# First layer of a two-layer graph network: the gates between the row gathers are placed anew

### What does this kernel compute?

```python
xl = (x @ W_lin.T).reshape(N, H, C)
ef = (edge_attr @ W_edge.T).reshape(-1, H, C)
x_j = xl[src]                      # the gathers of this document
x_i = xl[dst]
alpha = (x_i * att_src).sum(-1) + (x_j * att_dst).sum(-1) + (ef * att_edge).sum(-1)
alpha = leaky_relu(alpha, 0.2)
e = exp(alpha - segment_max(alpha, dst)[dst])
alpha = e / (segment_sum(e, dst)[dst] + 1e-16)
out = segment_sum(x_j * alpha[..., None], dst) + bias + x
out = elu(layernorm(out) * gamma + beta)
x = layernorm(x + out)             # then q, k and v are made of it for the second layer
```

### What does the change do?

The gates move. Before: one gate every four tiles from tile 8 on (and at tile 0); from tile 24 to 68 the k-th of them waits for the k-th group's copy, which gives four gathers a group; tile 72 waits for the turned sums, tile 92 for the turned x1, tile 0 for q's copy. After: tiles 20 to 26 follow the first message, tiles 27, 34, 41, 48 and 55 wait for the copies of groups 2, 4, 6, 8 and 10, tile 62 waits for the turned sums and tile 82 for q's copy; tiles 0 and 92 have no gate.

```diff
         def follow(t, s):
 
-            if t == 0:
-                wait_here(pool, q_part_copied, s, pool_gate)
-            elif t < 16:
+            if t in (8, 12):
                 wait_here(pool, dve_to_pe, STEPS * s - STEPS + (2 if t == 8 else 4), pool_gate)
             elif t == 16:
                 wait_here(pool, shifted, s, pool_gate)
             elif t == 20:
                 wait_here(pool, msg_made, s * CHUNK_GROUPS - CHUNK_GROUPS + 1, pool_gate)
-            elif t < 72:
-                wait_here(pool, sum_rows_copied, s * CHUNK_GROUPS - CHUNK_GROUPS + (t - 20) // 4, pool_gate)
-            elif t == 72:
+            elif 20 < t < 62 and (t - 20) % 7 == 0:
+                wait_here(pool, sum_rows_copied, s * CHUNK_GROUPS - CHUNK_GROUPS + 2 * (t - 20) // 7, pool_gate)
+            elif t == 62:
                 wait_here(pool, fin_turned, s, pool_gate)
-            elif t == 92:
-                wait_here(pool, x1_turned, s, pool_gate)
+            elif t == 82:
+                wait_here(pool, q_part_copied, s + 1, pool_gate)
 
         def chunk(h, nth, s, tiles, before, following, first=False):
...
             for t in range(tiles):
-                if (t == 0 or t >= 8) and t % 4 == 0 and not first:
+                if not first:
                     follow(t, s)
```

### What did one profiled run look like?

The page is one execution under the profiler, slowest core; times in us unless marked ns, Lnnn a source line. Parts: engine busy times, 40 slices in busy tenths (PEclk is TensorE's granted clock), DMA queues, the critical chain, the costliest instruction groups (busy, mean ns, idle before and its releaser), DMA issues.

```text
span 4955.5 us, 47561 instructions
## 1 busy us (share of the span) xinstructions
PE 2046.0 (41%) x10492; PEld 1687.8 (34%) x10492; DVE 2685.2 (54%) x5080; ACT 246.5 (5%) x611; POOL 3082.5 (62%) x3263
## 2 busy tenths in 40 slices
PE   2344545444454444445433334343433343434343
PEld 1223333323333333233323333333333333333333
DVE  2344454444455444445455666666666666666666
ACT  1000000000000000000010000000000000000000
POOL 6566666666666666666616666666666666666665
PEclk6566666666666666666665555555555555555555
DMA  6333343333334333334326566666666665655564
GB/s 150 100 100 107 108 116 104 107 102 102 109 108 115 104 105 99 103 103 117 103 86 192 181 186 188 188 185 185 187 185 187 190 184 185 194 180 183 185 191 138
DMA packets 373132, 711.23 MB, mean 144 GB/s; under 512 B 129320, under 2 KB 216664, under 8 KB 372824
## 3 DMA queue, kind: packets, MB, share of 16 engines
q0 software_dynamic: 130160, 326.22, 24.5%
q1 hardware_dynamic: 197896, 354.70, 22.6%
q10 hardware_dynamic: 45024, 29.80, 2.0%
HBM read 682.29 MB, written 28.15 MB: 143 GB/s over the span
## 4 chain that ended last, share of the span: by engine, by line
issue 30%; another core or an unknown queue 26%; POOL 20%; DVE 9%; PE 7%; DVEq 3%; DMA 2%; ACT 2%; SPq 1%; POOLq 0%; ACTq 0%
POOL ring L1274 17%; POOL ring L556 3%; PE psum L662 2%; PE psum L1313 1%; DVE psum L1429 1%; DVE ring L1427 1%; DMA ring<-kv_table,den_cols 1%; DVE psum L1424 1%; DVEq L1425 1%; ACT work L767 1%; PE psum L669 1%; DVEq L1410 0%; DVE ring L1438 0%; SPq L516 0%
## 5 line engine op out<-in xcount | busy, mean ns | idle before, releaser
L556 POOL DMA_INDIRECT ring<-x_table,idx x1612 | 1526.1, 947 | 927.7 <-issue 475.3
L1274 POOL DMA_INDIRECT ring<-kv_table,den_cols x1516 | 1439.5, 950 | 775.7 <-issue 430.5
L1313 PE MATMUL psum<-work,ring 128*128 128x42 f32 x3232 | 735.4, 420 | 1424.1 <-DVE ring L1438 950.2
L1313 PEld LDWEIGHTS psum<-work,ring 128*128 128x128 f32 x3232 | 704.5, 330 | 1479.8 <-DVE ring L1438 984.1
L662 PE MATMUL psum<-work 128*42 128x132 f32 x3232 | 601.6, 363 | 42.6 <-issue 34.4
L662 PEld LDWEIGHTS psum<-work 128*42 128x42 f32 x3232 | 492.3, 160 | 118.7 <-issue 47.8
L1424 DVE TENSOR_TENSOR psum<-psum,ring 128x1024 f32<-128x1024 f32 x202 | 248.0, 1228 | 302.0 <-issue 191.0
L1414 DVE TENSOR_TENSOR work<-dst_all,psum 126x1024 bf16<-126x1024 int32 x202 | 246.7, 1221 | 273.8 <-remote 177.7
L864 DVE TENSOR_TENSOR work<-dst_all,psum 126x1024 bf16<-126x1024 int32 x204 | 249.2, 1221 | 168.3 <-DMA dst_all<-dst_row_dram 92.9
L976 DVE TENSOR_TENSOR sumT<-sumT,psum 128x42 f32 x202 | 40.2, 199 | 542.9 <-PE psum L670 505.6
L1427 DVE TENSOR_TENSOR ring<-psum,ring 128x1024 f32<-128x1024 f32 x202 | 247.4, 1225 | 19.5 <-issue 8.2
(11 more groups left out here) (200 smaller groups left out, 2021.3 us busy)
## 6 DMA issues: line engine op xcount, KB each, us to landing
dst_all<-dst_row_dram SPq DMA_DIRECT2D x406, 512.0 KB
ring<-ea_dram SPq DMA_DIRECT2D x202, 512.0 KB
ring<-x_table,idx POOLq DMA_INDIRECT x1612
ring<-kv_table,den_cols POOLq DMA_INDIRECT x1516
ea_pair<-ea_turned_dram SPq DMA_DIRECT2D x102, 128.0 KB
kv_table<-work ACTq DMA_DIRECT2D x17, 512.0 KB
q_table<-work ACTq DMA_DIRECT2D x17, 384.0 KB
ring<-q_table SPq DMA_DIRECT2D x202, 31.5 KB
```

Of the source, the lines that this page charges most:

```text
L556: pool.indirect_dma_start(x_rows[:, h * CHUNK_TILES + t, :], None, k["x_table"], bass.IndirectOffsetOnAxis(idx[h][:, t:t + 1], 0))\
L1274: pool.indirect_dma_start(kv[j][:, t, :], None, k["kv_table"], bass.IndirectOffsetOnAxis(index[:, tile:tile + 1], 0))\
L1313: last = pe.matmul(sum_ps[j % 2], message[j % 2][:, t, :], onehot[j][:, t, :], start=t == 0, stop=t == GROUP - 1)
```

### How long did it take before?

| | |
|---|---|
| time, median of 3 | 4956.82 us |
| the profiled execution: its time / its span | 4957.9 / 4955.5 us |
| VectorE / TensorE / GpSimd / ScalarE busy | 54% / 41% / 62% / 5% of the span |
| gathers of the first layer, L556 | 1612, 1526.1 us busy, 947 ns each |
| GpSimd idle before them | 927.7 us |
| TensorE's granted clock | 0.574 |

### Faster or slower?

New time over old: 1.0277, so slower.

The changed kernel takes 5096.05 us (median of 8 runs, 5086.16 to 5107.35) against 4956.39 us for the kernel before in the same comparison: ratio 1.0277, 95% interval 1.0257 to 1.0296, so 140 us slower. The profiled execution has a span of 5084.5 us. All of the difference lies in the first layer: the last `fin_turned` matmul starts at 2687.1 us instead of 2548.6.

What follows compares the result with a forecast made beforehand. The prediction took GpSimd's gathers and pauses as the bound: 12.5 + 2.5 - 7.5 = 7.5 us a chunk, times 16 gated chunks, 120 us slower, from 4957 to about 5075 us, range 4900 to 5260.

Steps and rivals of the forecast that it cites:

- GpSimd's gathers and pauses bound the time around the change: Loop over groups and finishing: GpSimd sets the time, 1.25 us a gather; a pair costs 8 x 1.25 + 2.5 = 12.5 us.
- Six gathers leave the loop, and that gives back 7.5 us a chunk: Loop over groups: one gather fewer in each of six pairs saves 6 x 1.25 = 7.5 us a chunk, if pauses stay.
- ways in which it may be worse: Loop's start and end: waiting for second copies may lengthen the pause; GpSimd idles during groups 11, 12 and turning; unsized.
- Ten more gathers and the gate at q cost 15 us a chunk: Before VectorE's L891 and L901: ten more gathers add 12.5 us a chunk, the pause at q's copy about 2.5 us.
- the gate at q may drain what holds this scan: Finishing: the gate at q's copy may drain what holds VectorE's L901, which waits 11.84 us; a better case, gain unsized.
- the forecast's own rule: Per chunk: 1.25 us for each gather added or removed, plus about 2.5 us for the gate at q; times 16 chunks.
- With seven gathers the copies are no longer held, and the kernel gets faster: Loop's six pairs: pauses go, 6 x 2.5 = 15 us a chunk, ending at 4835 us; faster by over 0.3% had chance 0.22.

### Why the time went up as forecast, and why not for the forecast's reasons

**The main cause.** GpSimd's gathers, one every 1.25 us, fill the first layer together with the pauses at the gates, and the change made the pauses longer: the idle time before the gathers rose from 927.7 to 1075.9 us, by 148, and the time by 140 (ratio 1.0277). The pauses grew because of where the bursts of gathers (gathers without a pause between two gates) now stand in the loop over the 12 groups of a chunk. The groups go in pairs, and ScalarE copies the sums of each. A burst used to follow the first copy of every pair; now it follows the second, and the last one follows copy 10. Two places pay for it. At the loop's end nothing is left for the time of copies 11 and 12 and the turning: 9.7 us of standing a chunk instead of 2.6. Spreading the same 42 gathers so that a burst follows copy 12 as well brought the ratio from 1.0277 to 1.0106. At the loop's start the pause lasts over two copies in a row: 9.7 us instead of 2.6. That and the rest of the phase is the remaining 1.1%: the same kernel with its bursts after the first copies took 0.9997 of the time before, though it has the change's 54 gathers beside finishing and maxima and its gate at q's copy. With the bursts turned to the second copies and nothing else changed, the kernel before took 1.0240; there the second long pause stood at the gate for the turned x1 and not at the loop's end.

**"GpSimd's gathers and pauses bound the time around the change": held.** With ten gathers of each chunk moved out of the loop and nothing else done, the loop became 12.1 us shorter (83.3 to 71.2) and the stretch outside it 13.0 us longer (62.2 to 75.2), where ten gathers are 12.5 us: both follow the number of gathers. The idle time before the gathers goes with the ratio only roughly: 927.7 us at 1, 934.9 at 0.9989, 958.2 at 0.9997, 1002.7 at 1.0106, 1021.5 at 1.0224, 1046.9 at 1.0240 and 1075.9 at 1.0277. Each is from one execution, and 958.2 and 1002.7 are from another chip, where the kernel before was not profiled.

**"Six gathers leave the loop, and that gives back 7.5 us a chunk": this step failed, in two ways.** First, the count: the loop has 42 gathers instead of 52, so ten leave it and not six (six bursts of eight became five of seven, and seven instead of four follow the first message). The ten that the forecast added elsewhere are the same ten, and 12.5 us against 12.5 us is nothing, as the kernel with these gathers moved and nothing else showed (0.9989). Second, the pauses: each pair did get shorter, from 12.53 to 11.14 us, with the pause of 2.7 us kept, but the first pause and the last took 7 us each. The forecast named both as ways in which it may be worse and put nothing for them into the sum. The loop thus takes 82.0 us instead of 83.3, 1.3 us less and not 7.5.

**"Ten more gathers and the gate at q cost 15 us a chunk": too much.** The ten gathers do take 12.5 us there. The gate pauses GpSimd for 4.7 us rather than 2.5 (70.2 us over 15), but it lets VectorE's first scan of the maxima start 1.01 us after its engine is free instead of 11.84, and the pause of 6 us at tile 8 is gone from all chunks but the first, with those at tiles 0 and 12. Outside the loop the chunk grew by 10.6 us. That way was named in the forecast (the gate at q may drain what holds this scan) and left out of the sum. The gate is no gain for that: without it the changed kernel had 1.0224 against 1.0277, since the loop's first pause halves then, 77.1 us over all chunks against 154.9.

**The sum.** 10.6 - 1.3 = 9.3 us a chunk against 15 - 7.5 = 7.5: two misses of opposite sign, and so 5096 us where 5075 was forecast. That the two lie so near each other is luck. With the right count the forecast's own rule would have given 12.5 + 2.5 - 12.5 = 2.5 us a chunk, about 4997 us. By pauses, the 9.3 us are 7.1 for the loop's first and 7.2 for its last, 4.4 for the gate at q, less 3.4 within the loop (one pause fewer) and 6.9 at tiles 0, 8, 12 and 92, and about 1 us of small gaps. Nor was the forecast's picture of the cause right, that gathers moved beside the finishing cost more there than the loop returns.

**"With seven gathers the copies are no longer held, and the kernel gets faster": did not happen.** The pauses within the loop went from 2.85 to 2.72 us. Even six gathers a burst leave 2.55 us. Only with no gathers in the loop did the holds go, at 8.5 us a pair; seven gathers and no pause would be 8.75.

### What carries over to other kernels?

When one engine's queue of work paces two stretches, the amount moved from one to the other is nearly free, and the sum of the engine's pauses is what a change must be judged by: list them gate by gate, the first and the last of a loop above all, before and after. Count the moved work at both ends: what one stretch gets, the other gives. A gate belongs right behind the event that is late anyway, so that the burst covers the next late one; one step further on, the engine waits for two in a row where it enters the loop, and the last events of the loop need a burst too. A pause that frees others has to be counted with the distance to the next place where they are held. A long wait of an engine that does not set the time costs nothing: VectorE waited 263.5 us for the rows in a kernel that took 0.9997 of the time before, and 263.6 us in the one that took 1.0277.

### What did the runs show of the hardware?

Some signals from TensorE came late at ScalarE or VectorE while GpSimd was gathering. In the kernel before, ScalarE's copy for the first group of a pair starts 1.7 to 1.8 us after a burst of eight gathers has ended and about 5 us after the last of its group's matmuls; the copy for the second group, which falls some three gathers into the next burst, starts as soon as its matmuls end. So it is not a strict stop (the ends of matmuls are modelled in the trace).

The signal came later past GpSimd's stop the more gathers lay behind its last pause of over 1.5 us. VectorE's first scan in the kernel before starts 2.2 to 2.9 us past GpSimd's last record in the four chunks with 8 or 12 such gathers, and 3.5 to 4.7 us in the eleven with 32 (1355.05 against 1350.41 in one). With 42 behind it, in the kernel with ten gathers moved and nothing else, it was 3.6 to 6.1 us. In the kernel that gathers nothing in the loop the first copy came 9.4 us past it (1532.26 - 1522.85, also the median), after 96 gathers with stops of 4.0 and 1.8 us among the last four. From ScalarE to TensorE no such hold was seen: the turning of a group's sums starts 0.15 us (median) after their copy in the kernel before. By what path the signal is held (the loads beside it, the gathers' own queue, or code fetched between) no run here tells, and it stays open.
